# Reordering GpSimd's chains and loads, and the split of the Gram matrix, in a one-core macaron block

### What is the reference?

```python
x = L0_attn_x                                   # (2, 2048, 512) float32
x = x + 0.5 * ffn(layernorm(x), w_fc, w_proj)
x = x + attn(layernorm(x), W, b)
x = x + 0.5 * ffn(layernorm(x), w_fc, w_proj)   # the same weights again

def ffn(x, w_fc, w_proj):                       # w_fc (2048, 512), w_proj (512, 2048)
    h = bitlinear(x, w_fc)                      # weights made ternary: sign(round(w / mean|w|)) * mean|w|
    h = gelu(h, exact)
    return bitlinear(h, w_proj)                 # bitlinear also normalizes its rows first
def attn(x, W, b):
    q, k, v = split(x @ W + b, 3)
    qn, kn = q / norm(q, axis=tokens), k / norm(k, axis=tokens)
    kv = sum(kn * v, axis=tokens)
    return qn * kv
```

### Which lines change?

Four things are moved. In GpSimd's tile the loads of x and WT come after the chains of the finished pairs; the first two row loads of the quad's second tile come before rows_A. Before the tiles, rows_F(1) and rows_F(2) come before the load of the third x tile, and VectorE takes the statistics of the second pair of rows in tile 0 at step 4 instead of step 10. The Gram matrix's high parts are taken at steps 0, 1, 1, 2 (before 0, 1, 2, 3) and the low parts at steps 2, 3, 3, 3 (before 0, 1, 2, 3); the diagonal of mu waits for all low parts.

```diff
             def tile(n, gram, nxt):
                 o, r = quad_of(n, 0)
+                if r == STEPS:
+                    load_row(o, 0, DC + 3, 8)
+                    load_row(o, 1, 2 * DC + 3, 9)
+                if n == 1:
+                    post(0)
+                elif gram:
+                    rows_A(n - 1, 0, 2)
+                if r == STEPS:
+                    load_row(o, 0, 0, 10)
+                    load_row(o, 1, 1, 12)
+                post(2 * n - 1)
+                if n == 1:
+                    for c in range(4):
+                        load_WT(c)
                 if n < NT - 2:
                     if n == NT - 4:
                         pool.wait_ge(u_lo, 8)
                     load_x(2 * (n + 2))
                     load_x(2 * (n + 2) + 1)
-                if n == 1:
-                    for c in range(4):
-                        load_WT(c)
-                if n == 1:
-                    post(0)
-                elif gram:
-                    rows_A(n - 1, 0, 2)
-                if r == STEPS:
-                    load_row(o, 0, DC + 3, 8)
-                    load_row(o, 1, 2 * DC + 3, 9)
-                    load_row(o, 0, 0, 10)
-                    load_row(o, 1, 1, 12)
-                post(2 * n - 1)
...
+            rows_F(1)
+            rows_F(2)
             pool.wait_ge(tern_p, 2)
             load_x(4)
             load_x(5)
-            rows_F(1)
-            rows_F(2)
             pool.wait_ge(tern_p, 4)
...
# ScalarE, quad(o, r)
-                if 0 <= r < DC:
-                    if r == 0:
-                        act.wait_ge(gram_saved, DC * TPB * (o + 1))
-                    nc.scalar.activation(GH[o][:, 0, r, r * P:D], Gacc[:, r, r * P:D], ACT.Copy).then_inc(g_hi, 1)
+                if r == 0:
+                    act.wait_ge(gram_saved, DC * TPB * (o + 1))
+                for c in {0: (0,), 1: (1, 2), 2: (3,)}.get(r, ()):
+                    nc.scalar.activation(GH[o][:, 0, c, c * P:D], Gacc[:, c, c * P:D], ACT.Copy).then_inc(g_hi, 1)
...
# VectorE, quad(o, r)
-                if 0 <= r < DC:
-                    dve.wait_ge(g_hi, DC * o + r + 1)
-                    V.tensor_tensor(GH[o][:, 1, r, r * P:D], Gacc[:, r, r * P:D], GH[o][:, 0, r, r * P:D],
+                for c in {2: (0,), 3: (1, 2, 3)}.get(r, ()):
+                    dve.wait_ge(g_hi, DC * o + c + 1)
+                    V.tensor_tensor(GH[o][:, 1, c, c * P:D], Gacc[:, c, c * P:D], GH[o][:, 0, c, c * P:D],
                                     ALU.subtract).then_inc(g_lo, 1)
...
                 if r == DC:
+                    dve.wait_ge(g_lo, DC * (o + 1))
...
# VectorE, next_rows(n, s, with_q)
-                if s == (4 if with_q or n == 0 else 2):
+                if s == (4 if with_q else 2):
                     stats_F(n, 0, with_q)
...
-                if s == (12 if with_q else 10):
+                if s == (12 if with_q else 4 if n == 0 else 10):
                     stats_F(n, 1, with_q)
```

### What does the profiler show before the change?

How to read it: one execution, slowest core, us unless ns; L and a number is a source line. 1 busy time by engine, 2 the same in 40 slices (tenths; PEclk the granted TensorE clock), 3 DMA queues, 4 the chain that set the end, 5 groups by cost and what they waited for, 6 DMA issues and landing times.

```text
span 1066.5 us, 16810 instructions
## 1 busy us (share of the span) xinstructions
PE 1029.5 (97%) x5204; PEld 485.7 (46%) x5204; DVE 777.8 (73%) x1362; ACT 742.9 (70%) x1634; POOL 434.4 (41%) x1124
## 2 busy tenths in 40 slices
PE   3998999999998999999999999999999999999997
PEld 1433454545454554454544545454444444444443
DVE  7988878787857666878778586668776767766644
ACT  6855868696868645778587585566777868766874
POOL 0258636363646437415354143434332334333311
PEclk9999999999999999999999999999999999999999
DMA  9569666569665547566647485765676777766754
GB/s 351 129 122 203 119 128 114 124 129 188 120 138 115 113 77 146 105 95 115 119 78 126 85 171 103 167 140 99 125 141 131 137 136 131 135 111 114 138 120 108
DMA packets 437001, 139.80 MB, mean 131 GB/s; under 512 B 425904, under 2 KB 425904, under 8 KB 436400
## 3 DMA queue, kind: packets, MB, share of 16 engines
q1 hardware_dynamic: 430848, 123.00, 61.0%
q0 software_dynamic: 4512, 15.73, 5.1%
q10 hardware_dynamic: 1552, 0.01, 0.1%
HBM read 25.17 MB, written 8.39 MB: 31 GB/s over the span
## 4 chain that ended last, share of the span: by engine, by line
PE 81%; DVE 6%; POOL 3%; issue 3%; ACT 3%; DMA 3%; SPq 0%; ACTq 0%; POOLq 0%; DVEq 0%
PE A L621 34%; PE H L570 17%; PE HY L570 9%; PE S L657 8%; PE HG L570 4%; PE S L638 3%; PE SQ L732 2%; PE SQ L638 1%; DMA scratch<-scratch 1%; DVE scratch L1099 1%; DVE SB L1403 1%; PE H L562 1%; PE SQ L744 1%; DVE wp L1405 1%; ACT scratch L875 1%
## 5 line engine op out<-in xcount | busy, mean ns | idle before, releaser
L621 PE MATMUL A<-wp,scratch 128*128 128x512 fp8e4 x1984 | 468.1, 379 | 0.1
L621 PEld LDWEIGHTS A<-wp,scratch 128*128 128x128 f16 x1984 | 193.9, 98 | 234.7 <-DMA scratch<-scratch 0.8
L1099 DVE SCALAR_TENSOR_TENSOR scratch<-scratch,kap 128x512 f16<-128x512 f32 x256 | 190.8, 746 | 107.1 <-ACT scratch L868 105.9
L570 PE MATMUL H<-wf,xT 128*128 128x512 fp8e4 x960 | 227.1, 379 | 4.0 <-DVE HG L1087 3.3
L868 ACT ACTIVATE scratch<-scratch,kap 128x512 f16<-128x512 f32 x256 | 184.7, 722 | 8.5 <-DMA scratch<-scratch 0.3
L875 ACT ACTIVATE scratch<-scratch 128x512 fp8e4<-128x512 f32 x256 | 157.4, 615 | 0.0
L570 PEld LDWEIGHTS H<-wf,xT 128*128 128x128 f16 x960 | 92.6, 98 | 114.2 <-DVE HG L1087 6.1
L461 POOL TENSOR_TENSOR g_half<-g_tot 128x8 f32<-128x8 f32 x32 | 8.4, 262 | 299.3 <-ACT scratch L875 299.2
L570 PE MATMUL HY<-wf,xT 128*128 128x512 fp8e4 x480 | 123.2, 379 | 0.0
L860 ACT ACTIVATE scratch<-scratch,hscale 128x512 f32<-128x512 f32 x60 | 43.3, 721 | 107.3 <-DVE scratch L1093 107.2
L860 ACT ACTIVATE scratch<-HY,hscale 128x512 f32<-128x512 f32 x60 | 41.0, 684 | 81.1 <-PE HY L570 81.1
(11 more groups left out here) (248 smaller groups left out, 1475.6 us busy)
## 6 DMA issues: line engine op xcount, KB each, us to landing
out<-X SPq DMA_DIRECT2D x32, 256.0 KB, 2.5
X<-x POOLq DMA_DIRECT2D x14, 512.0 KB, 5.2
X<-wfT SPq DMA_DIRECT2D x4, 1024.0 KB, 9.9
scratch<-scratch SPq DMA_TRANSPOSE x256, 3.2
qT<-WT POOLq DMA_DIRECT2D x12, 256.0 KB, 3.0
Gacc<-WT POOLq DMA_DIRECT2D x12, 256.0 KB, 3.7
X<-wpT SPq DMA_DIRECT2D x2, 1024.0 KB, 16.0
scratch<-wpT SPq DMA_DIRECT2D x2, 1024.0 KB, 16.5
```

The costliest lines, as they stand in the source:

```text
L570: last = nc.tensor.matmul(dst[:], xT_block(G // 2, rows, h, c), wf[:, G % 2, block, c, :], start=start and c == 0 and h == 0, stop=False, ...
L621: last = nc.tensor.matmul(A_of(u)[:], GT[:, Q % T_RING, 4 * h + f, :], wp[:, 4 * j + f, :], start=(first and f == 0 and h == 0), stop=(las ...
L1099: V.scalar_tensor_tensor(g[:, D:2 * D], gf[:, Q % G_RING, :], kap[:, 0:1], g[:, 0:D], ALU.mult, ALU.subtract).then_inc(lo_done, 1)
```

### How long did it take before?

| what | value |
|---|---|
| time before, median of 3 | 1070.48 us (1069.92 to 1070.48) |
| the profiled execution's own time | 1068.32 us |
| its span | 1066.5 us |
| TensorE (PE) busy | 1029.5 us, 97% |
| VectorE (DVE) busy | 777.8 us, 73% |
| ScalarE (ACT) busy | 742.9 us, 70% |
| GpSimd (POOL) busy | 434.4 us, 41% |
| share of PE in the chain that ended last | 81% |

### What happened to the run time?

Change in run time: -0.27%.

| | before | after |
|---|---|---|
| time, median | 1070.48 us (20 runs, 1068.13 to 1074.66) | 1066.68 us (20 runs, 1064.39 to 1076.63) |
| ratio | | 0.9973, 95% interval 0.996 to 0.9986 |
| the profiled execution's own time | 1068.32 us | 1069.3 us |
| its span | 1066.5 us | 1067.5 us |
| PE busy | 1029.5 us | 1029.8 us |

The change makes the kernel faster by 0.27%, 2.9 us by the ratio. The profiled execution after is 2.6 us slower than its median and the one before 2.2 us faster than its own, so single traces are compared here by what waits in them, not by their spans.

The account below looks back on a forecast made before the run. TensorE, busy 97% of the span, was taken as the bound, so only its waits could be won: 3.4 + 2.7 + 2.6 + 1.0 = 9.7, less about 1.2, is 8.5 us. Forecast 1062.0 us, 8 in 10 between 1058.5 and 1066.5.

Parts of the forecast that it names:

- The Gram split: At the Gram matrix's high and low parts: two steps of distance remove about 2.7 of 3.3 us of late HG additions.
- the row load: At VectorE's dot products: with the load in front of the row chain, TensorE's 2.6 us wait in the quadratic term goes.
- the one on the loads: WT and x loads leave some 10 us later, behind two finished pairs: a third of a 3.2 us transpose wait, 1 us.
- the first tile's part: In tile 0: TensorE's 1.98 us wait for a gelu and the slow eight matmuls behind it go, about 3.4 us.
- strongest way to a slower end: Delayed 3 MB of loads stall several tile 1 transposes by 3 us each, bunched low parts delay HG: near 1073 us.
- the 1.2 us taken off in the forecast: At the Gram split: a cost of about 1.2 us for VectorE's bunched low parts, three in one step.

### Why was the prediction wrong?

The forecast was 1062.0 us (1058.5 to 1066.5), a gain of 8.5; measured are 1066.68 us and a gain of 2.9 us by the ratio. The direction was right. The Gram split and the row load did what was forecast. The step that failed is the one on the loads, priced at +1 us; and the first tile's part was priced at 3.4 us by the wait that it removes, without the loads that it lets go earlier.

- **The main cause of the measured outcome: the loads of x and WT, moved behind the finished pairs, now meet a transposed row piece that TensorE needs soon.** (A row piece is a part of the next up product's rows, turned by a DMA transpose that SyncE issues.) The prediction counted this move as a gain of 1 us, on the ground that a late transpose of 3.2 us would partly go. Alone on the kernel before, the move cost 7.4 us (1078.25 against 1070.81 us; ratio 1.0066), and the wait of the up product for transposed rows rose from 0.6 to 9.4 us. In the changed kernel that wait is 8.9 us, the longest 5.2, and the half clock behind the longest adds 2.5. With the loads kept back until the third piece of each tile had landed, it fell to 0.7 us; the time did not follow (1069.11 us, ratio 0.9986), because GpSimd's next chain then came late and VectorE's additions into HG held TensorE for 7.0 us. The page "DMA: Bandwidth & Descriptors" of the Trainium skill, section "Issuing engines are not separate DMA queues", says that DMAs issued by different engines run on the same 16 DMA engines and interleave; the trace agrees: transposes issued by SyncE landed in 11.9 us beside GpSimd's loads and in 3.2 at the median. The prediction looked at the transpose that the loads had hurt and not at the one that stands where they go: in the kernel before the same loads had slowed a row piece too (11.1 us to land), but one for which no matmul waited. The prediction named stalls of transposes in tile 1 as its strongest way to a slower end, at 3 us each (found: 5.2, and 1.9 and 1.1 in tiles 3 and 5), but gave that way too little weight.

- **Why then undoing the loads' move wins nothing.** Without it the changed kernel took 1066.41 us, against 1066.68 with it. The ratios of the two, 0.9958 (0.9943 to 0.9973) and 0.9973 (0.996 to 0.9986), do not tell them apart. With the row chains of tile 0 early, GpSimd is free at 67 us, and 4 MB of loads leave at once into the last row piece of tile 0, which then lands after 14.0 us; TensorE stands 9.95 us. The early chains alone, on the kernel before, cost 5.9 us (1075.97 against 1070.10) with the same wait, 10.10 us. In the changed kernel GpSimd's chains of the finished pairs stand ahead of the loads and wait for the end of tile 0's gelus; they hold six of these eight loads back to 94.55 us, and the 10 us shrink to 0.7. So the loads' move takes away the loss of the early chains, while its own stays (a longest wait of 5.2 us here, 4.8 when it was made alone). Losses of 7.4 and 5.9 us and gains of 3.1 and 2.6 would add up to 7.6 lost; the kernel gained 2.9, and the 10.5 us between are of the size of the wait that goes. The prediction priced each part by itself and added up.

- **Tile 0, forecast 3.4 us.** The wait was read rightly, its size a little off: the idle time fell from 1.98 us to 1.39, in another step of the tile, and the half clock behind it (3.31 us for eight matmuls, 1.90 after) went. By the start of the first up product and of the product that closes tile 0 in both traces, the tile took 51.1 us before and 48.5 after: 2.6 us. GpSimd's chain began ten us earlier but took 15 us instead of 7, because it now runs beside VectorE's long passes over the weights. In the timeline of the kernel after:

```profile
49.26 2.35 DVE L1407 SCALAR_TENSOR_TENSOR wp<-X,theta,SB 128x2048 fp8e4<-128x2048 f32 x1
49.35 2.35 POOL L418 TENSOR_SCALAR pF<-pF 128x2 f32<-128x2 f32 x1
```

  The operation on two elements per partition lasts as long as VectorE's; in the kernel before, beside an idle VectorE, the same one took 0.24 us. "SBUF — State Buffer" in the Trainium skill, section "SBUF: two separate sides", says that VectorE and GpSimd share a port pair that one of them holds for a whole instruction, among others when VectorE's has two inputs in SBUF and GpSimd's reads SBUF. These two lines, with X and SB as VectorE's inputs, agree with it.

- **The Gram split, forecast 2.7 us.** Right: alone it gave 3.1 us by the medians (1067.68 against 1070.81), and the 1.2 us taken off in the forecast for VectorE's three low parts in one step were not paid; in the changed kernel they take 1.08 us and TensorE does not wait behind them.

- **The row load ahead of the row chain, forecast 2.6 us.** Right by the trace: TensorE's wait of 2.6 us for VectorE in the quadratic term (a dot product that had stood for that row load) is gone after the change, and the same 2.6 us stand in each of the three kernels run without this part (the split alone, the loads' move alone, the first tile's part alone). It was not timed by itself.

- **The sum.** By the two traces, 2.6 (tile 0) + 2.8 (Gram split) + 2.6 (row load) = 8.0 us are won; lost are 7.7 (the 5.2 with its half clock) + 1.9 + 1.1, less the 3.7 that the loads had cost at their old place: 7.0. That leaves 1.0; the spans, less the waits at the start (1066.5 - 15.0 and 1067.5 - 16.6), give 0.6; the runs say 2.9. The account is blurred. One wait of 1.4 us of the down product at 744.94 us, where none of the moved loads is near, stands in the traces of all four kernels that have the loads behind the pairs or later (1.30 to 1.49 us) and in none of the four others; why is open. And waits in tile 1 differ between executions of the same code. In the kernel with the split alone, whose code for tile 1 is that of before, the waits in tile 1 were 0.6 for the transpose and 2.6 for HG where the trace of before has 3.2 and 0.5. The transpose's share is explained: issued together with the WT loads in both, it landed in 13.2 us there and in 15.7 before, 2.5 us less, and the wait is 2.6 us shorter. Why it landed sooner beside the same loads is open. A wait of 3 us in one trace of one execution carries an uncertainty of that order.

### What carries over to other kernels?

A bulk load is priced by what is in flight where it will land in time, not by what it disturbs where it stands now: list the latency-bound transfers in the new place before moving it, with the slack of each, as no matmul waited here for a row piece that landed in 11.1 us, and one waited 5.2 us for a piece that landed in 11.9. When a chain in front of a queue of loads gets faster, the loads behind it move too, so a part that frees an issuing engine has to be judged together with what that engine then sends. Parts that share a resource do not add up: here two losses of 7.4 and 5.9 us stood beside parts worth 5.7 (3.1 timed, 2.6 by the trace), and the whole was a gain of 2.9.

### What did the runs show of the hardware?

- A DMA transpose is slowed at its issue as well as in its transfer: SyncE's issue of one row piece took 4.04 to 9.93 us beside GpSimd's loads of 3 to 4 MB, 5.41 beside 1 MB, and 1.29 at the median. A transpose whose own issue was short can land late too: in the kernel before, one issued in 1.24 us at the moment the loads left landed after 15.7 us. Later transposes of SyncE stand behind a long issue: in the kernel before, the next was issued at 95.99 us, when the issue of 6.57 us begun at 89.33 was over.
- TensorE's longest wait for a transpose in tile 1, by where the 3 MB leave: in front of the chains, as before the change, 3.2 us (0.6 in another trace of the same placement); behind the pairs 5.2, and 4.8 without the rest of the change; held until the third piece has landed 1.9; behind the next row chain 10.8. With the row chains of tile 0 early and the loads in front, 4 MB leave together and the wait is about 10 us at the end of tile 0.
- The clock: after idle stretches of 5.2 and about 10 us the granted clock was 0.50 (1.2 GHz) and the loss came on top, 2.5 us in the first case. After shorter ones it went either way: eight matmuls took 3.31 us behind 1.98 us of idle in tile 0, 2.88 behind 2.57 in tile 1 with the Gram split alone, and 3.37 behind 3.61 with the loads behind the next row chain, but 1.89, full clock, behind 3.16 us in tile 1 of the kernel before.
